# The silu of z stays in PSUM, and three of four projections of z move to later units

## The edit

Silu writes its result back to `misc` rather than to `zs` in SBUF, and the gate product reads it there and writes `zs`. The next projection of z waits for the gate product rather than for silu. Three of the four projections are in later units, as are their silus, and the gate products are in units 15, 20 and 25 instead of 16, 20 and 26. The wait that guards `zs` against the output projections of the batch before goes from ScalarE to VectorE.

```diff
-        Z_AT = (10, 14, 18, 22)
-        SILU_AT = (13, 17, 21, 25)
-        GATE_AT = (16, 20, 26)
+        Z_AT = (10, 17, 22, 27)
+        SILU_AT = (13, 19, 24, 30)
+        GATE_AT = (15, 20, 25)
...
                 if c == 0:
                     pe.wait_ge(res_done, SEED + TT * b)
                 else:
-                    pe.wait_ge(zs_done, SEED + IC * b + c)
+                    pe.wait_ge(gate_done, SEED + IC * b + c)
...
                 def gate_rows(c):
-                    if c == 0:
-                        act.wait_ge(op_mm, SEED + TT * b)
                     act.wait_ge(z_mm, SEED + IC * b + c + 1)
-                    nc.scalar.activation(zs[:, c, :], misc, ACT.Silu).then_inc(zs_done, 1)
+                    nc.scalar.activation(misc, misc, ACT.Silu).then_inc(zs_done, 1)
...
             def gated(b, c):
                 dve.wait_ge(gate_st, SEED + IC * b + c + 1)
                 dve.wait_ge(zs_done, SEED + IC * b + c + 1)
-                nc.vector.tensor_tensor(zs[:, c, :], zs[:, c, :], gate[:, c % 2, :], ALU.mult).then_inc(gate_done, 1)
+                if c == 0:
+                    dve.wait_ge(op_mm, SEED + TT * b)
+                nc.vector.tensor_tensor(zs[:, c, :], misc, gate[:, c % 2, :], ALU.mult).then_inc(gate_done, 1)
```

## What the kernel has to compute

```python
xz = jnp.einsum('bld,ed->ble', x, in_proj_w)
xi, z = jnp.split(xz, 2, axis=-1)
...
def step(h, inp):
    a, bu, c = inp
    h = a * h + bu
    y = jnp.einsum('bdn,bn->bd', h, c)
    return (h, y)
...
y = y + xc * D
y = y * _silu(z)
return jnp.einsum('bld,ed->ble', y, out_proj_w)
```

## Baseline

| what | us |
|---|---|
| time, median of 3 runs (1703.35 to 1707.66) | 1705.92 |
| the profiled execution's own time | 1705.14 |
| its span in the profile | 1703.3 |
| VectorE busy in the stretch 350 to 470 us | 117.94 of 120 |
| TensorE busy there | 92.49 |
| GpSimd busy there | 80.64 |
| ScalarE busy there | 55.50 |

### One profiled run, no edit

How to read it: one execution, slowest core, us unless ns; L and a number is a source line. 1 busy time by engine, 2 the same in 40 slices (tenths; PEclk the granted TensorE clock), 3 DMA queues, 4 the chain that set the end, 5 groups by cost and what they waited for, 6 DMA issues and landing times.

```text
span 1703.3 us, 19551 instructions
## 1 busy us (share of the span) xinstructions
PE 1309.1 (77%) x5539; PEld 685.6 (40%) x5579; DVE 1072.0 (63%) x1554; ACT 672.9 (40%) x1195; POOL 491.9 (29%) x279
## 2 busy tenths in 40 slices
PE   6662777877868776896798779778989159999991
PEld 2220232423323324332342234224325059999991
DVE  4886999999999995555655655555563222323324
ACT  3554454453543541443344334432433123444432
POOL 2133967666666633000000000000000531122222
PEclk8876999999999998999999999999998579999995
DMA  5301011020020003100100010000008511111104
GB/s 173 110 1 62 1 51 48 13 86 13 12 99 0 12 0 130 62 1 1 62 1 1 25 39 0 0 25 16 1 1 288 191 64 35 37 37 37 37 28 154
DMA packets 47789, 83.14 MB, mean 49 GB/s; under 512 B 5782, under 2 KB 34198, under 8 KB 45302
## 3 DMA queue, kind: packets, MB, share of 16 engines
q1 hardware_dynamic: 44328, 73.19, 12.7%
q0 software_dynamic: 3408, 9.33, 1.5%
HBM read 65.80 MB, written 16.71 MB: 48 GB/s over the span
## 4 chain that ended last, share of the span: by engine, by line
PE 45%; DVE 7%; issue 3%; POOL 2%; ACT 2%; another core or an unknown queue 1%; DMA 1%; DVEq 0%; ACTq 0%; SPq 0%; POOLq 0%
PE bank L947 8%; PE bank L958 8%; PE bank L780 6%; PE bank L731 5%; PE bank L767 3%; PE bank L769 3%; PE bank L743 3%; POOL sorted_x L1250 2%; PE bank L703 2%; DVE arena L1474 2%; PE bank L840 2%; PE bank L733 1%; PE bank L817 1%; ACT arena L1076 1%
## 5 line engine op out<-in xcount | busy, mean ns | idle before, releaser
L1194 POOL TENSOR_TENSOR arena<-arena 128x1024 f32<-128x1024 f32 x128 | 300.3, 2356 | 131.5 <-PE bank L649 129.0
L1347 DVE TENSOR_TENSOR_SCAN arena<-bank,arena 128x1024 f32<-128x1024 f32 x128 | 291.2, 2277 | 4.5 <-POOL arena L1194 4.5
L649 PE MATMUL bank<-arena,cst 128*128 128x512 f32 x512 | 260.0, 633 | 0.8
L1055 ACT ACTIVATE bank<-arena 128x511 f32 x256 | 166.2, 681 | 233.6 <-DVE arena L1347 233.3
L1443 DVE CUSTOM_DVE_ANT_0 arena<-bank,arena 128x512 bf16<-128x512 f32 x256 | 168.6, 689 | 116.2 <-PE bank L743 80.0
L628 PE MATMUL bank<-arena,onehot 96*128 (+1 forms) x256 | 80.1, 395 | 137.9 <-DVE arena L1380 131.1
L1076 ACT ACTIVATE arena<-bank 128x512 bf16<-128x512 f32 x128 | 76.4, 597 | 261.4 <-PE bank L733 261.4
L1096 ACT ACTIVATE arena<-bank 128x512 f32<-128x512 f32 x256 | 149.4, 596 | 58.3 <-PE bank L769 53.3
L1135 ACT ACTIVATE arena<-bank,arena 128x128 f32<-128x128 f32 x312 | 89.3, 370 | 178.9 <-PE bank L947 178.9
L1380 DVE TENSOR_TENSOR arena<-arena,bank 128x1024 f32<-128x1024 f32 x128 | 152.8, 1194 | 8.6 <-PE bank L628 8.6
L947 PE MATMUL bank<-arena 128*128 128x128 f32 x1248 | 147.3, 276 | 0.2 <-DVE arena L1646 0.2
(11 more groups left out here) (180 smaller groups left out, 1727.1 us busy)
## 6 DMA issues: line engine op xcount, KB each, us to landing
arena<-b_rows SPq DMA_DIRECT2D x16, 1024.0 KB, 4.6
arena<-in_we SPq DMA_DIRECT2D x16, 1024.0 KB, 13.1
arena<-sorted_x SPq DMA_DIRECT2D x39, 128.5 KB
arena<-in_mask SPq DMA_DIRECT2D x4, 1024.0 KB, 5.2
arena<-in_maskT SPq DMA_DIRECT2D x4, 1024.0 KB, 5.2
arena<-results SPq DMA_DIRECT2D x8, 512.0 KB, 7.7
sorted_x<-arena SPq DMA_DIRECT2D x1, 2570.0 KB, 11.5
sorted_x<-arena SPq DMA_DIRECT2D x1, 2441.5 KB, 10.8
```

The lines of the kernel that those rows point to most:

```text
L649: last = nc.tensor.matmul(ybank, ident, hs[:, u % RH, j, :], start=q == 0 and j == 0, stop=q == NQ - 1 and j == QN - 1)
L1055: last = nc.scalar.activation(dA[:, u % RA, j, 1:], delta[:, c, tok(b, L - 1, 1)], ACT.Exp, scale=A_neg[:, c, n:n + 1])
L1194: nc.gpsimd.tensor_tensor(hs[:, u % RH], dx[:, c % 2:c % 2 + 1, :].broadcast_to([P, QN, L]), Ball[:, q * QN:(q + 1) * QN, :], ALU.mult).th ...
L1347: nc.vector.tensor_tensor_scan(h, banks[:, u % RA * QN * L:(u % RA + 1) * QN * L], h, 0.0, ALU.mult, ALU.add).then_inc(scan_done, 1)
```

## Measured

New time over old: 0.9953, so close to no change.

The changed kernel took 1695.97 us as the median of 9 runs (1693.38 to 1697.87), against 1703.35 us for the kernel before in 9 runs (1700.08 to 1707.66). The ratio is 0.9953 with a 95% interval of 0.9939 to 0.9968, so the change is worth 5 to 10 us.

What follows compares the result with a forecast made beforehand. The prediction took VectorE to bound the scan stage. From 1705.9 us it subtracted 15 us for the gate product and added 3 us for stalls, giving about 1694 us, range 1689 to 1703.

Steps and rivals of the forecast that it cites:

- VectorE sets the pace of the stage: Scan stage: the scan never waited between 200 and 600 us, so each microsecond less on VectorE is one less overall.
- The gate product saves 16 x 0.94 = 15 us: VectorE's gate product: with z in PSUM each of 16 calls takes 0.68 us instead of 1.62, saving 15 us.
- The wait of the projection of z for the gate product costs nothing: TensorE's projection of z: misc is held until the gate product, which the new units respect, so no cost.
- Silu two units behind the projection: Scan stage: late decay factors stall VectorE about 0.3 us at unit 20, 0.5 at unit 25; 3 us over four batches.
- Silu into PSUM takes 0.08 us longer: ScalarE's silu: writing its result to PSUM may take 0.08 us longer.
- The case against the change: Scan stage: table switches and a late projection make eight tight silus stall VectorE 2.3 us each, not 0.4; ends at 1709 us.

Runs made afterwards that it cites:

- in the second: The unchanged changed kernel against the kernel before, run again beside the experiments on one chip: 1692.23 against 1703.60 us, ratio 0.9946.

## Afterwards

### Why the prediction was right, and which term was too small

The main cause of the measured gain is that VectorE's gate product (silu of z times the gate) no longer waits for a product of GpSimd that is in progress. With two SBUF operands it averaged 1.54 us over its 16 calls and took up to 2.45 us; with one operand in PSUM all took 0.68 or 0.69 us, which is 13.6 us less on the engine that sets the pace of the scan stage. Two measurements show that it was the wait. In the kernel before, with both operands left in SBUF and GpSimd only held back from starting a product at those moments, all 16 calls took 0.67 to 0.69 us and the kernel fell from 1703.6 to 1689.5 us. In the changed kernel nine calls began under a running GpSimd product, and with one operand in PSUM they took 0.68 us. The Trainium skill says this in "SBUF — State Buffer", section "Who interferes with whom": a VectorE instruction with two SBUF inputs contends with a GpSimd instruction that reads SBUF, and the later one blocks. The trace agrees: all eleven slowed calls of the kernel before ended 0.55 us after GpSimd's product had ended.

Point by point:

- That VectorE sets the pace of the stage, so that its savings are the kernel's: right. Holding GpSimd back saved 13.7 us on the gate product and 14.1 us of the median.
- The gate product saves 16 x 0.94 = 15 us: right in kind, somewhat too large. The mean of 1.62 us came from a stretch with 13 of the 16 calls; over all 16 it was 1.54 us, and the saving 13.6 us.
- The wait of the projection of z for the gate product costs nothing: right, the traces show no wait of the projection that it ended.
- Silu two units behind the projection makes the scans wait for their decays (ScalarE's exponentials, which come after silu) by about 0.3 us at unit 20 and 0.5 us at unit 25, 3 us in all: right in mechanism, too small in size. This is the term that was mis-sized. The waits were 0.39 and 0.74 us in most batches, and 5.6 us in all in the trace (4.5 us in another trace of the same kernel). One reason is in the forecast's own working. Its rows add up to 4.10 + 0.6 + 1.28 + 1.30 = 7.28 us for the decays, where it put 7.4 (7.33 was measured), and it had VectorE ready after 6.9 us by adding four durations. Consecutive VectorE instructions overlap by about 0.08 us in the profile, and VectorE was ready after 6.63 us. The other is the granted clock: in one batch it was 0.50 for a while ahead of and during the projection, whose matmuls took 2.35 us instead of 1.88, and that wait alone was 1.50 us. With the second and third silu and gate product moved one unit later the waits were gone and the kernel took 1687.7 us against 1692.2 us.
- Silu into PSUM takes 0.08 us longer: wrong. It took 582 ns, against 598 ns into SBUF.
- Not foreseen: the waits of the Cp product (VectorE's product with C) for the spread of C, which TensorE writes, fell by 3.6 us in the traces, for the benefit of the change. In the kernel before, a wait of 0.82 us stood behind the projection of unit 22 in each batch, and one more behind that of unit 18 in the first batch, each after a stretch at the clock of 0.50. Of these five waits one of 0.48 us is left in the changed kernel. Neither half of the change did this alone: the new units with silu still in SBUF had 10.8 us of such waits, and the old units with GpSimd held back, which also gives the short gate product, 7.8 us, against 8.6 us before and 5.0 us in the changed kernel.
- The case against the change (each tight silu stalls VectorE by 2.3 us, and the gain is lost) did not come true, but the ground was near: with the new units and silu still in SBUF, seven waits were 1.5 us each, and that kernel took 1716.4 us, 12.8 us longer than before.

The forecast of 12 us less stands against a measured 5 to 10 us (median 7.4) in the first comparison and 11.4 us in the second. It started from 1705.9 us, the median of three runs of the kernel before; over nine runs that median was 1703.35 us. So the forecast of 1694 us came within 2 us of the measured 1695.97 us, while the step of 12 us was larger than the measured one: part of that closeness is luck. The terms of the traces give 13.6 + 3.6 - 5.6 - 1.0 = 10.6 us. What is left between these is within the spread of the kernels' own runs (1700 to 1708 and 1690 to 1698 us), and its cause stays open.

### What to carry to other kernels

VectorE's gate products differed by a factor of three at equal shapes, because they waited inside their own duration, and the idle column did not show it. Where a group looks like that, lay its ends beside GpSimd's. Here either one operand in PSUM or keeping GpSimd from starting at that moment took the wait away, and the second needed no new units. Before work is moved closer to its producer, count the whole chain (projection, silu, table load, exponentials) against what the pacing engine does meanwhile, and ask for room for the low clock as well: one unit more of distance was worth 4.6 us here.

### What the hardware showed that was not expected

- A slow instruction on VectorE can cost again through TensorE's clock. With the new units alone, a gate product of 2.13 us left TensorE idle for 3.04 us; the granted clock was then 0.50, the 1.2 GHz level, and the next four state matmuls took 3.03 us instead of 1.88, and the projection 2.58 instead of 1.88. The same idle time of 3.04 us came seven times in that scan stage, and each time the next four state matmuls took 3.03 to 3.62 us. The scans' waits for decays were 11.4 us there, against 4.5 to 5.6 us with the short gate product. In the kernel before the same idle time of 3.04 us precedes a clock of 0.50, in these stretches of its trace (busy us and instructions of TensorE, its weight loads, VectorE, ScalarE and GpSimd, then the granted clock, DMA share and GB/s; in the first TensorE is idle):

```profile
366.00:368.00 2.00, 0.00 (x0) 0.00 (x0) 2.00 (x3) 0.92 (x2) 1.45 (x1) 1.00 0.97 401
...
370.00:372.00 2.00, 2.00 (x4) 0.95 (x3) 2.00 (x3) 1.67 (x3) 0.07 (x1) 0.50 0.00 0
```

  Low stretches also came where TensorE had waited less: with GpSimd held back, four matmuls took 3.43 us after a wait of 1.93 us, and in one batch of the changed kernel 3.25 us after a wait of 1.58 us. So long waits are one way to them and not the only one.
- The meeting of two products holds back whichever is later. With the new units alone, a GpSimd product that began 0.02 us after a gate product with two SBUF operands took 2.86 us instead of 2.35. In the changed kernel one began 0.01 us after a gate product with one operand in PSUM and took 2.35 us.
- A silu with its source and its result in the same PSUM bank took 582 ns (583 in one call), 16 ns less than with its result in SBUF.
- ScalarE's switch of tables cost 1.28 us between the end of silu and the start of the exponentials, with 0.02 us on either side, 1.32 us in all. The Trainium skill, in "ScalarE: Activation LUTs", section "What ACT_TABLE_LOAD costs", has the same 1283 ns for the load but 2.66 us for a whole switch with its drain. The measured 1.32 us decides for this case.
